# Two attentions whose value bias moves from single-row products on TensorE to the bias operand of a later ScalarE copy

## The edit

The products of the bias row are left out in both attentions. The bias is laid out as a column, one value per partition, and the ScalarE copy of the result (4 of 128x512 in L1b, 16 of 128x128 in L2a) becomes an Identity with that column as its bias. The sections without a bias of values get a bias of 0.0 there. The row of weights per section is 127 columns shorter.

```diff
-                ("wo", 128, lambda: i[p + "Wo"].T), ("bv", 128, lambda: rows(i[p + "bv"][None, :])),
-                ("bq", 1, lambda: col(i[p + "bq"][o])), ("bk", 1, lambda: col(i[p + "bk"][o])), ("bo", 1, lambda: col(i[p + "bo"]))]
+                ("wo", 128, lambda: i[p + "Wo"].T),
+                ("bv", 1, lambda: col(i[p + "bv"])), ("bq", 1, lambda: col(i[p + "bq"][o])), ("bk", 1, lambda: col(i[p + "bk"][o])), ("bo", 1, lambda: col(i[p + "bo"]))]
...
-        def attention_act(e, w, s, scale, causal):
+        def attention_act(e, w, s, scale, causal, bv):
...
-                    copy(e, ATTT[:, cs(c)], bank(ring(n))).then_inc(*F.at_out.up((s, c)))
+                    e.activation(ATTT[:, cs(c)], bank(ring(n)), ACT.Identity, bias=bv).then_inc(*F.at_out.up((s, c)))
...
-        def project_v_pe(e, w, s, n, ready, W, bname, heads, banks):
+        def project_v_pe(e, w, s, n, ready, W, heads, banks):
...
-                more = [(C("ONE")[0:1, :], W(bname)[0:1, :])] if bname else []
-                mm(e, bank(b, 8 * heads), (n[:, ts_(i)], W("wv")), *more).then_inc(*F.v_mm.up((s, i)))
+                mm(e, bank(b, 8 * heads), (n[:, ts_(i)], W("wv"))).then_inc(*F.v_mm.up((s, i)))
...
-            attention_act(e, w, s, float(8.0 ** -0.5), causal)
+            attention_act(e, w, s, float(8.0 ** -0.5), causal, W("bv") if biased else 0.0)
...
-                mm(e, bank(k, 128), (n[:, ts_(i)], W("wv")), (C("ONE")[0:1, :], W("bv")[0:1, :])).then_inc(*F.one_v.up((s, i)))
+                mm(e, bank(k, 128), (n[:, ts_(i)], W("wv"))).then_inc(*F.one_v.up((s, i)))
...
-                    copy(e, n[:, ts_(8 * b + i)], bank(6 + u % 2, 128)).then_inc(*F.one_out.up((s, u - 2)))
+                    e.activation(n[:, ts_(8 * b + i)], bank(6 + u % 2, 128), ACT.Identity, bias=W("bv")).then_inc(*F.one_out.up((s, u - 2)))
```

More of the change, by code:

```diff
@@ L1372, in l0b_pe @@
                 free[k + 1] = F.rope_sin.on((s, j))
-            project_v_pe(e, w, s, n, normal(s), W, None, 4, OWN8)
+            project_v_pe(e, w, s, n, normal(s), W, 4, OWN8)
             attention_pe(e, w, s, V4, lambda h: 9 * (h // 4), False, W("wo"), x_added(s))
@@ L1381, in l0b_act @@
             fetch_act(e, w, s)
-            attention_act(e, w, s, float(np.float32(128.0) ** np.float32(-0.5)), False)
+            attention_act(e, w, s, float(np.float32(128.0) ** np.float32(-0.5)), False, 0.0)
         def l0b_dve(e, w, s, W):
@@ L1410, in program, with attn16_pe @@
         SIDES = [("wq", "bq", QP), ("wk", "bk", KP)]
-        def attn16_pe(e, w, s, W, n, ready, causal, bv, added):
+        def attn16_pe(e, w, s, W, n, ready, causal, added):
             for j in range(8):
@@ L1418, in attn16_pe @@
                 free[j] = F.split_rest.on((s, j))
-            project_v_pe(e, w, s, n, ready, W, bv, 16, OWN8)
+            project_v_pe(e, w, s, n, ready, W, 16, OWN8)
             attention_pe(e, w, s, V16, lambda h: 9 * h, causal, W("wo"), added)
@@ L1445, in l1b_pe @@
         def l1b_pe(e, w, s, W):
-            attn16_pe(e, w, s, W, big(0), normal(s), False, "bv", x_added(s))
+            attn16_pe(e, w, s, W, big(0), normal(s), False, x_added(s))
         def l1b_act(e, w, s, W):
@@ L2692, in l3f_pe @@
             n, h, hm = big(0), big(10), big(3)
-            attn16_pe(e, w, s, W, h, normal((s, 1)), True, None, lambda c: F.moe_x1.on((s, c)))
+            attn16_pe(e, w, s, W, h, normal((s, 1)), True, lambda c: F.moe_x1.on((s, c)))
             drain(ln_pe(e, w, (s, 2), n, lambda c: [F.moe_x1.on((s, c))], ALL, LA, LB))
```

## The computation

```python
def _L1_attn_b_ref(...):          # 16 heads of 8 features, 2 sequences of 1024 tokens
    q, k, v = x @ Wq.T + bq, x @ Wk.T + bk, x @ Wv.T + bv
    out = softmax(q @ k.T * 8 ** -0.5) @ v
    return out @ Wo.T + bo

def _L2_attn_a_ref(...):          # one head of 128 features, causal
    Q, K, V = x @ Wq.T + bq, x @ Wk.T + bk, x @ Wv.T + bv
    out = softmax(causal(Q @ K.T) * 128 ** -0.5) @ V
    return out @ Wo.T + bo
```

## Baseline

| what | value |
|---|---|
| median of 3 runs | 4534.56 us |
| the profiled execution's own time, its span | 4527.08 us, 4525.2 us |
| TensorE matmul busy | 4023.1 us, 89% |
| VectorE busy | 3016.4 us, 67% |
| ScalarE busy | 2342.0 us, 52% |
| products of one row (1x128 by 1x128, float32) | 64 instructions, 22.3 us busy |
| granted clock of TensorE in L1b, 1268.7 to 1272.8 and 1272.8 to 1288.6 us | 1.00 and 0.51 |
| granted clock in L2a, 2248.5 to 2252.6, 2252.6 to 2269.0, 2269.0 to 2276.0, 2276.0 to 2300.0 us | 1.00, 0.50, 0.50, 0.99 |
| ScalarE, 128x512: copy (line 518), Identity with a bias per partition (line 2153) | 0.60 us, 0.69 us |

### Its profile

One profiled execution on the slowest core, in us unless ns is written; L12 is line 12 of the kernel. 1 busy time (PEld: TensorE's weight loads), 2 busy tenths in 40 slices (PEclk: granted clock), 3 DMA queues, 4 the chain that ended last, 5 costly groups with the idle time before them and its releaser, 6 DMA issues.

```text
span 4525.2 us, 62760 instructions
## 1 busy us (share of the span) xinstructions
PE 4023.1 (89%) x22768; PEld 1973.0 (44%) x22768; DVE 3016.4 (67%) x7202; ACT 2342.0 (52%) x4061; POOL 1222.7 (27%) x1835
## 2 busy tenths in 40 slices
PE   8899979999899989999887778889998999969999
PEld 5222335556532235555553224555554334433343
DVE  4899466777578967777344995566666883268832
ACT  4477634555447774555345553444443674326732
POOL 1100123333210013333111663111113233443334
PEclk9799978999879998999888899899998898979999
DMA  1100002111010011111000000000001100011000
GB/s 55 29 15 16 36 12 71 39 34 41 6 57 23 16 43 43 38 34 33 6 7 5 1 0 9 9 17 9 17 20 36 29 19 1 1 47 30 16 1 9
DMA packets 48332, 104.83 MB, mean 23 GB/s; under 512 B 15220, under 2 KB 15220, under 8 KB 46744
## 3 DMA queue, kind: packets, MB, share of 16 engines
q1 hardware_dynamic: 46872, 99.26, 8.0%
q10 hardware_dynamic: 1152, 1.57, 0.2%
HBM read 41.01 MB, written 1.05 MB: 9 GB/s over the span
## 4 chain that ended last, share of the span: by engine, by line
PE 57%; DVE 27%; ACT 7%; POOL 4%; issue 3%; DMA 1%; ACTq 1%; SPq 0%; POOLq 0%; DVEq 0%
PE PS L511 32%; DVE SM L1274 7%; PE PS L1184 7%; PE PS L1136 5%; DVE AR L2539 3%; PE PS L2735 3%; DVE AR L515 2%; PE PS L1166 2%; PE PS L538 1%; PE PS L1848 1%; ACT PS L2483 1%; PE PS L1838 1%; ACT AR L518 1%; DVE SM L1980 1%; POOL SV L608 1%
## 5 line engine op out<-in xcount | busy, mean ns | idle before, releaser
L511 PE MATMUL PS<-AR,WS 128*128 128x512 f32 (+1 forms) x2112 | 1061.2, 642 | 78.3 <-DVE AR L515 30.6
L1236 ACT ACTIVATE AR<-PS 128x1024 f32<-128x1024 f32 (+3 forms) x896 | 788.9, 932 | 206.5 <-PE PS L1166 202.2
L1274 DVE TENSOR_REDUCE SM<-PS 128x1 f32<-128x512 f32 x1280 | 803.6, 683 | 71.5 <-PE PS L1136 70.3
L518 ACT ACTIVATE AR<-PS 128x512 f32<-128x512 f32 (+6 forms) x600 | 367.9, 625 | 539.4 <-PE PS L511 417.8
L511 PEld LDWEIGHTS PS<-AR,WS 128*128 128x128 f32 (+1 forms) x2112 | 403.4, 202 | 541.6 <-issue 411.4
L1136 PE MATMUL PS<-AR 51*128 51x512 bf16 (+3 forms) x1792 | 508.6, 384 | 61.6 <-DVE SM L1274 16.3
L1184 PE MATMUL PS<-AR 128*32 128x512 f32 (+3 forms) x3584 | 448.4, 573 | 2.5 <-POOL AR L1326 1.9
L1919 ACT ACTIVATE AR<-PS,SM 128x128 f32<-128x128 f32 x512 | 229.6, 452 | 416.5 <-DVE SM L1982 412.5
L1136 PEld LDWEIGHTS PS<-AR 51*128 51x128 bf16 x1792 | 133.2, 94 | 599.4 <-DVE SM L1274 410.0
L2060 POOL TENSOR_TENSOR AR<-AR,SM 128x256 f32<-128x256 f32 x256 | 162.8, 636 | 542.2 <-DVE SM L1986 542.2
L511 PE MATMUL PS<-AR,H 115*115 115x128 bf16 (+3 forms) x912 | 210.0, 309 | 103.0 <-DVE TP L2542 37.5
(11 more groups left out here) (322 smaller groups left out, 7322.8 us busy)
## 6 DMA issues: line engine op xcount, KB each, us to landing
TP<-RAW SPq DMA_DIRECT2D x512, 64.0 KB, 2.0
AR<-AR SPq DMA_DIRECT2D x720, 32.0 KB
WS<-wall SPq DMA_DIRECT2D x4, 3654.5 KB, 11.2
WS<-wall SPq DMA_DIRECT2D x8, 902.5 KB, 4.4
WS<-wall SPq DMA_DIRECT2D x2, 3334.5 KB, 10.8
WS<-wall SPq DMA_DIRECT2D x1, 2384.0 KB, 9.1
WS<-wall SPq DMA_DIRECT2D x1, 1543.5 KB, 6.0
AR<-AR ACTq DMA_DIRECT2D x48, 32.0 KB
```

The source lines that it names most:

```text
L511: t = e.matmul(o, l, r, start=(n == 0), stop=(n == len(pairs) - 1))
L518: return e.activation(o, i, ACT.Copy, scale=1.0)
L1236: e.activation(pv[:, :, off:512], sv[:, :, off:512], ACT.Exp, scale=scale).then_inc(*F.at_exp.up((s, u, p2)))
L1274: e.tensor_reduce(top, bank(ring(n + g), m), AX.X, ALU.max).then_inc(*F.at_max.up((s, k, i, rr, k0, g)))
```

## A guess before measuring

The prediction took TensorE's stream of v tiles to bound the kernel in both attentions until the scores begin. It summed 10.2 + 6.3 - 0.5 = 16.0 us off 4534.56, giving 4518.5 us, range 4510 to 4526.

## Timing with the edit

The edit hardly moved the run time (-0.43%).

The changed kernel takes 4513.15 us (median of 7 runs, 4503.83 to 4526.21) against 4534.56 us (7 runs, 4522.17 to 4540.60). The ratio is 0.9957, with a 95% interval of 0.9941 to 0.9974: 19.5 us less, between 12 and 27 us.

The account below looks back on a forecast made before the run.

Parts of the forecast that it names:

- a single-row product costs its own slot: In both attentions' streams of v: single-row products last like 128x128 ones, 0.79 against 0.80 us, so they are half the stream.
- The one-head attention was taken as 10.2 us: From first v product to first score, 20.40 us: dropping 16 single-row products saves 10.2 us.
- that halving: One-head attention's stream of v: both product kinds last alike, so single rows make up half of 20.40 us, 10.2 us.
- a later fall of the clock: One-head attention: the clock may fall after as many microseconds, with more tiles through, making the saving 11.5 us.
- 1 or 2 us lost if the low clock lasted into the scores: One-head attention: the low clock may last longer into the scores and take back 1 or 2 us of the saving.
- The 16-head attention was taken as 6.3 us: First v product to first score product: 19.85 us falls to 13.52, where the rearranging DMAs bind, saving 6.3 us.
- The ScalarE side: Result copies: biased Identity costs 0.09 us more per 128x512, 4 and 16 smaller ones, under 1.5 us, mostly off the path.
- the 0.5 us that the sum took off for it: Deduction of 0.5 us from the summed savings, for the biased Identities on ScalarE in both attentions.
- The rival, two table loads around each of 16 row tiles: One-head attention: Identity pulls in 1.28 us table loads between Exps, 41 us, giving about 4560 us; slower by over 0.2%: 0.03.

## Looking back

### Why the prediction was right, and which of its terms was mis-sized

The forecast was 4518.5 us, 16.0 less than before, in a range of 4510 to 4526 us, and the time is 4513.15 us. Its direction and its range held. Its sum was too small, in one term, and for that term the reason was wrong and not only the size: it held that a single-row product costs its own slot, and a run that kept every slot gained as much as the change, as far as the timing can tell. That the time still fell in the range is to that extent luck. Of the 16.0 us 10.2 rested on this reason, and the range was just wide enough for the 23.8 us that the stages are worth by the traces (4510.8 us).

**The main cause.** The single-row products cost far more than their own slots. Alternating with the 128-row products of v they made both slow, and they pulled TensorE's clock down. The run that shows it kept all 32 second products and only made them 128 rows deep, with ones and a bias padded by zeros: it took 4511.4 us where the kernel before took 4531.9 (ratio 0.9954, 0.9937 to 0.9970; the change 0.9957), and its stretch from the first product of v to the first score in the one-head attention was 7.67 us in place of 20.40.

**The one-head attention was taken as 10.2 us and is worth 17.7.** The forecast read 0.80 and 0.79 us for the two shapes, found them alike, and gave the single rows half of the 20.40 us from the first product of v to the first score. The step that failed is that halving: it took the 128-row product's time as its own, though that time was made by its neighbour. The stretch is 4.10 us after the change. The 16.3 us won in it are made up so, by an estimate from the distances of the starts:
- 3.6 us are the slots of the second products: 7.67 us with them 128 rows deep, less 4.10 without them.
- About 6 us are the alternation, at the full clock: a pair took 0.83 us with a single row in it and 0.45 with two 128-row products, times 16. With the single-row products kept but grouped by eight the two shapes took 0.25 and 0.24 us each, and the stretch 9.84 us.
- About 7 us are the clock: it was 0.5 for 11 of the 16 pairs, which took 1.45 us each in place of 0.83. It fell in both profiled runs in which the shapes alternate there, and in none of the three without single-row products (the change, its one-head half alone, and the run with 128-row second products). With grouped single rows, which do not alternate, it fell twice, each time behind a block of eight of them.

In the scores behind, 1.4 us more came back (49.65 us in place of 51.03 from the first score to the last copy), as they now start at the full clock. The forecast had weighed 11.5 us for a later fall of the clock, and 1 or 2 us lost if the low clock lasted into the scores; that the clock would not fall at all was not among its cases.

On the alternation, the Trainium skill, page TensorEngine Tiling (Array Packing), section Key Properties, says that changing the tiling mode, and not only the tile, drains TensorE. If a product of one row is another mode than one of 128, that is the 0.19 us by which each product of the alternating stream is longer (0.415 less 0.223 us). The runs agree with it as far as the price goes with the number of switches: 31 of them cost about 6 us, and the 3 of the grouped products about 0.5 (9.84 us less 1.7 for the low clock, against 7.67 without a switch). No run shows the drain itself. The Trainium skill, page TensorE: Matmul & The Clock Gate, section LDWEIGHTS (loading the stationary operand), says that a weight load's time goes with its columns and not its rows. The trace agrees: in the kernel before, at the clock of 1, the two weight loads of a 128-row product took 0.30 us and those of a single-row one 0.29.

**The 16-head attention was taken as 6.3 us and is worth 6.1.** Here the forecast did not halve. It read the stretch off the same code run without a bias in the third group, 13.52 us, ending in a wait for the rearranging DMA. After the change it is 13.71 us, with 2.80 us of that wait. With the second products kept 128 rows deep it is 13.70 us: once the alternation is gone the stream has slack, and the DMA ends the stretch. After the change the clock still fell in part of this stretch, to 0.75 on the mean (0.61 before), and cost nothing. This half alone took 4528.05 us against 4531.9 (ratio 0.9990, 0.9980 to 1.0000).

**The ScalarE side was right for one instruction and cost nothing on the path.** An Identity with the bias column takes 688 ns where one with a bias of 0.0 takes 599, on 128x512, and 368 where the copy takes 277, on 128x128. The Trainium skill, page ScalarE: Activation LUTs, section What ACT_TABLE_LOAD costs, gives about 93 ns for each operand of one value per partition; the trace agrees, with 89 and 91. The twenty together are 1.8 us of ScalarE's time, not under 1.5 as the forecast had it. In the one-head attention, where 16 of them stand, none of it is on the path: from the first score to the last copy it is 49.65 us with the biases and 49.66 with plain copies at the same clock. So the 0.5 us that the sum took off for it did not show. The rival, two table loads around each of 16 row tiles and a time of 4560 us, did not come: there is one load ahead of these Exps, as before.

**What the whole time shows and what it does not.** The stages give 23.8 us, the timing 19.5 with an interval of 12 to 27. The two agree, but the timing could not have told 16 from 24 us. A stretch of local attention ahead of the change ran at a mean clock of 0.93 in the profiled execution before and 0.88 in the one after, and the first product of v came 19.7 us later in the second; these two spans alone, 4525.2 and 4524.4 us, would show no gain. Why the clock differs there from one execution to the next was not looked into.

### What to carry to other kernels

A small product that breaks a stream of full ones is priced by what the stream becomes without it, and the best source is the same loop elsewhere in the program without the small product, not its own row. If a bias has to be added on TensorE, give it as many rows as its neighbours, padded with zeros, or group the single-row products over several banks, which here still let the clock fall; better, put it where an engine off the path already touches the data, which cost nothing here. When a stage shrinks, look at the next wait in it: in one attention the DMA took over after 6.1 us, in the other nothing did.

### What was not expected of the hardware

- Products of 1 and of 128 rows in turn take 0.415 us each at the clock of 1 and 0.72 at 0.5, each in a stream of its like about 0.22 to 0.25 and, for 128 rows, 0.43 to 0.45 at 0.5.
- A block of eight single-row products without idle time (1.97 us) was followed by a fall of the granted clock; a stream with as many 128-row products in their stead was not, and the mean clock of the stretch was 0.83 with the one and 1.00 with the other.
- 16 products more or less, as deep as their neighbours, in a stage that ends in a wait for a DMA, made no difference: 13.70 and 13.71 us.
